# Fourth chunk's weights added to the third's on GpSimd for two of four heads, in the first attention of a decoder's second layer

### Which function is being tuned?

```python
# x: (2, 512, 256), H = 16 heads, D = 32
q = jnp.einsum('bsc,hcd->bhsd', xn, wq)
k = jnp.einsum('btc,hcd->bhtd', yn, wk)
v = jnp.einsum('btc,hcd->bhtd', yn, wv)
a = jax.nn.softmax(jnp.einsum('bhsd,bhtd->bhst', q, k) * D ** (-0.5), axis=-1)
if causal:
    s, t = (a.shape[-2], a.shape[-1])
    mask = (jnp.arange(t)[None, :] > jnp.arange(s)[:, None]).astype(a.dtype)
    a = a * mask
o = jnp.einsum('bhst,bhtd->bhsd', a, v)
```

### What was edited?

A new function, `heads_summed`, tells how many heads of a chunk are summed with the next one. For jobs 0 to 5 of the first attention it is now two for the third chunk: GpSimd adds heads 0 and 1 of the fourth chunk's weights to the third's. The fourth chunk's `den` covers heads 2 and 3 alone (`"rest"`) and stays in the step after its chunk. The third chunk's `den` (four heads, heads 0 and 1 of them sums) moves from the step after the third chunk to three steps later, and is now the last one of its job: `settle_den` and the four parts up to `divide` come two steps later than before. The two heads' sums come at the start of the step after the fourth chunk. Where two jobs' parts meet in a step, `zip_longest` joins them. The second attention is left as it was.

```diff
@@ order
-                    if s > 2 and self.is_summed(s - 3):
+                    if s > 2 and self.heads_summed(s - 3) > 2:
                         yield "sum", (*self.step_of(s - 3), q + 2)
...
-                            turns = self.turns(den[0])
+                            turns = [a + b for a, b in itertools.zip_longest(turns, self.turns(den[0]), fillvalue=[])]
@@
+    def heads_summed(self, step):
+
+        n, c = self.step_of(step)
+        i, count, last = self.chunks(n).index(c), len(self.chunks(n)), len(self.jobs) - 1
+        if not self.own_den or i % 2:
+            return 0
+        if self.jobs[n].mode == "upper":
+            return (4 if n < last else 0) if i == 0 else 2 if n < last - 1 else 0
+        return 4 if i < count - 2 or n < last else 0
+
     def is_summed(self, step):
-
-        n, c = self.step_of(step)
-        i, count = self.chunks(n).index(c), len(self.chunks(n))
-        if not self.own_den or i % 2:
-            return False
-        return i == 0 and n < len(self.jobs) - 1 if self.jobs[n].mode == "upper" else i < count - 2 or n < len(self.jobs) - 1
+        return self.heads_summed(step) > 0
@@ dens_of
-        if self.own_den and step > 0 and self.has(step - 1) and not self.is_summed(step - 1) and not (step > 1 and self.is_summed(step - 2)):
-            dens.append((*self.step_of(step - 1), "all"))
+        if self.own_den and step > 0 and self.has(step - 1) and not self.is_summed(step - 1):
+            summed = self.heads_summed(step - 2) if step > 1 else 0
+            if summed < 4:
+                dens.append((*self.step_of(step - 1), "rest" if summed else "all"))
@@ tensor_den
-        for h in range(4):
-            if self.is_summed(s):
+        for h in range(2 if part == "rest" else 0, 4):
+            if h < self.heads_summed(s):
                 w.wait_ge(*self.summed.at(n, c, h if part == "all" else h // 2 + 2 * (part == "right")))
             t = e.matmul(ps[32 * h:32 * h + 32, 7, queries], self.k.const.ones[:, 0:32], self.weights(n, c)[:, h, queries], start=start, stop=stop)
@@ wait_weights_free
-            w.wait_ge(*self.summed.at(*self.step_of(s - 1), 3))
+            w.wait_ge(*self.summed.at(*self.step_of(s - 1), self.heads_summed(s - 1) - 1))
+            if self.heads_summed(s - 1) < 4:
+                w.wait_ge(*self.den_made.at(*self.step_of(s), "rest"))
```

More of the change, by code:

```diff
@@ L1 @@
+import itertools
 import math
@@ L1481, in dens_of @@
             dens.append((*self.step_of(step - 4), "right" if self.by_halves(self.step_of(step - 4)[0]) else "all"))
-        if self.own_den and step > 0 and self.has(step - 1) and not self.is_summed(step - 1) and not (step > 1 and self.is_summed(step - 2)):
-            dens.append((*self.step_of(step - 1), "all"))
+        if self.own_den and step > 0 and self.has(step - 1) and not self.is_summed(step - 1):
+            summed = self.heads_summed(step - 2) if step > 1 else 0
+            if summed < 4:
+                dens.append((*self.step_of(step - 1), "rest" if summed else "all"))
         return dens
-    DEN_QUERIES = {"left": slice(0, S // 2), "right": slice(S // 2, S), "all": slice(0, S)}
+    DEN_QUERIES = {"left": slice(0, S // 2), "right": slice(S // 2, S), "all": slice(0, S), "rest": slice(0, S)}
     def by_halves(self, n):
```

### Where does the old version spend its time?

One profiled execution on the slowest core, in us unless ns is written; L12 is line 12 of the kernel. 1 busy time (PEld: TensorE's weight loads), 2 busy tenths in 40 slices (PEclk: granted clock), 3 DMA queues, 4 the chain that ended last, 5 costly groups with the idle time before them and its releaser, 6 DMA issues.

```text
span 1451.5 us, 24824 instructions
## 1 busy us (share of the span) xinstructions
PE 1394.6 (96%) x9902; PEld 801.1 (55%) x9902; DVE 837.1 (58%) x1736; ACT 762.2 (53%) x1161; POOL 576.1 (40%) x629
## 2 busy tenths in 40 slices
PE   8999999999999999999999999999999999999997
PEld 5577863333333257887653443654344443768996
DVE  3288637668999746225763775337788882223321
ACT  4544325666676656333254777442688886333330
POOL 3043225233333441731021575501688887506111
PEclk9999999999999999999999999999999999999999
DMA  7000000000110027871400000503000001662100
GB/s 231 1 1 1 1 12 1 8 9 16 52 32 22 8 94 248 298 240 61 43 23 0 9 25 24 164 26 137 1 9 13 13 9 46 241 217 92 54 10 9
DMA packets 81761, 90.85 MB, mean 63 GB/s; under 512 B 31921, under 2 KB 65677, under 8 KB 80494
## 3 DMA queue, kind: packets, MB, share of 16 engines
q1 hardware_dynamic: 78734, 83.01, 18.4%
q0 software_dynamic: 2912, 6.26, 1.2%
HBM read 67.92 MB, written 21.48 MB: 62 GB/s over the span
## 4 chain that ended last, share of the span: by engine, by line
PE 81%; DVE 7%; POOL 5%; ACT 3%; issue 2%; DMA 1%; SPq 0%; POOLq 0%; DVEq 0%; ACTq 0%
PE psum L1712 12%; PE psum L1731 10%; PE psum L1676 6%; PE psum L4126 5%; PE psum L736 4%; PE psum L3387 4%; PE psum L3378 4%; PE psum L1928 3%; PE psum L1754 3%; PE psum L4137 3%; PE psum L3356 2%; PE psum L724 2%; PE psum L751 2%; PE psum L1962 2%; PE psum L794 2%
## 5 line engine op out<-in xcount | busy, mean ns | idle before, releaser
L1841 DVE TENSOR_REDUCE a_nm<-psum 128x1 f32<-128x512 f32 x302 | 199.1, 686 | 91.0 <-PE psum L1676 86.1
L1841 DVE TENSOR_REDUCE xa_nm<-psum 128x1 f32<-128x512 f32 x256 | 161.8, 682 | 49.6 <-PE psum L1676 44.0
L1766 ACT ACTIVATE xn<-psum 128x1024 f32<-128x1024 f32 (+1 forms) x96 | 86.2, 949 | 51.0 <-PE psum L1712 51.0
L1766 ACT ACTIVATE a_w<-psum 128x1024 f32<-128x1024 f32 x86 | 83.4, 1021 | 18.9 <-PE psum L1712 18.5
L1766 ACT ACTIVATE xa_w<-psum 128x1024 f32<-128x1024 f32 (+2 forms) x96 | 79.7, 885 | 19.6 <-PE psum L1712 19.4
L1712 PE MATMUL psum<-a2qT,a2kT 32*128 32x512 f32 x512 | 85.8, 595 | 0.0
L1676 PE MATMUL psum<-a2kr,a2qr 32*128 32x512 bf16 x256 | 66.8, 389 | 6.5 <-DVE a_nm L1841 5.8
L1676 PE MATMUL psum<-xa_ckr,xa_cqr 32*128 32x512 bf16 x256 | 65.7, 382 | 1.7 <-POOL xa_ckr L1975 1.0
L1708 PE MATMUL psum<-a_mrow,onesb 2*128 2x512 bf16 x384 | 62.5, 385 | 0.6 <-ACT a2w L1766 0.3
L1773 ACT ACTIVATE a_kept<-psum 128x512 f32<-128x512 f32 x82 | 49.3, 601 | 23.4 <-PE psum L1676 22.7
L670 POOL TENSOR_SCALAR pf_kdd<-pf_kdd 128x1024 f32<-128x1024 f32 x8 | 22.2, 2773 | 98.1 <-ACT pf_kdd L841 98.1
(11 more groups left out here) (591 smaller groups left out, 3447.5 us busy)
## 6 DMA issues: line engine op xcount, KB each, us to landing
mo_w<-in_L_ffn_W SPq DMA_DIRECT2D x14, 1024.0 KB, 7.9
sw_wv<-in_L_ffn_w_v SPq DMA_DIRECT2D x4, 2048.0 KB, 19.0
scratch_a2v<-co_stages SPq DMA_DIRECT2D x16, 256.0 KB, 3.1
scratch_a2k<-co_stages SPq DMA_DIRECT2D x16, 256.0 KB, 5.7
a2kT<-scratch_a2k SPq DMA_DIRECT2D x8, 512.0 KB, 8.1
a2v<-scratch_a2v SPq DMA_DIRECT2D x4, 1024.0 KB, 12.0
sw_wp<-in_L_ffn_w_proj SPq DMA_DIRECT2D x4, 1024.0 KB, 19.6
a_raw<-scratch_a_dens SPq DMA_DIRECT2D x56, 64.0 KB, 2.1
```

The lines of the kernel that those rows point to most:

```text
L1766: e.activation(self.weights(n, c)[:, 2 * jj:2 * jj + 2, lo:S], ps[:, pr:pr + 2, lo:S], ACT.Exp, scale=self.scale).then_inc(*self.weighed.m ...
L1841: e.tensor_reduce(self.nm[n % 3][:, q, part, h:h + 1], view, AX.X, ALU.max, negate=True).then_inc(*self.max_taken.mark(*i))
```

### How fast was the old version?

| what | value |
|---|---|
| median of 3 runs | 1458.06 us (1454.08, 1458.06, 1461.87) |
| profiled execution: its own time, its span | 1453.48 us, 1451.5 us |
| TensorE matmul busy | 1394.6 us, 96% |
| VectorE busy | 837.1 us, 58% |
| ScalarE busy | 762.2 us, 53% |
| GpSimd busy | 576.1 us, 40% |
| the first attention's steps, 804 to 912 us of the span: TensorE, VectorE, ScalarE, GpSimd busy | 100.9, 68.3, 79.6, 67.5 us of 108 |
| chain of work that ended last: TensorE, VectorE, GpSimd | 81%, 7%, 5% |

### What was predicted before the run?

TensorE was taken to bound the first attention, busy 14.77 of 16 us. Later cuts (6.5 us) and the uncovered copy (perhaps 0.4 us a job), less shrinking waits, were taken as 6 us: 1464 us, 8 in 10 between 1457 and 1470.

### Did it help?

The kernel now needs 1.1% more time.

The changed kernel takes 1473.87 us in the median of ten runs (1468.26 to 1475.35), the kernel before 1457.14 us beside it: 16.7 us more, a ratio of 1.0113 with a 95% interval of 1.0094 to 1.0133. The profiled execution took 1472.87 us, with a span of 1471.1 us.

The account below looks back on a forecast made before the run.

Parts of the forecast that it names:

- the halved denominator gives nothing back: First attention, fourth chunk: two heads still take the four heads' 0.86 us on TensorE, whose sum stays unchanged.
- GpSimd gets about 15.7 us more work: First attention: two more sums a job, 2.62 us, six times; GpSimd goes from about 9 to nearly 12 us a job.
- the moved multiplication makes the fourth chunk's cut late in five jobs: Multiplication by the inverse (1.29 us) precedes two sums; TensorE's 0.26 us wait grows about 1.3 us a job, 6.5 us.
- 0.4 us a job on the moved denominator: In the first attention the moved denominator no longer covers the copy of the row maxima, perhaps 0.4 us a job.
- other waits shrink while TensorE stands still: First attention: other waits shrink during TensorE's longer waits, no size given for this; 6 us more taken in all.
- The way to the other side: Strongest way to not slower: two heads take 0.43 us, six times; GpSimd's delays fit the slack before each diagonal product.

### Why the prediction had the direction right and the size wrong

The forecast was 1464 us, between 1457 and 1470; measured were 1473.87 us, 16.7 us over the kernel before where some 6 had been forecast. The largest chance, 0.53, stood on a change within 0.5%; slower by more than that had 0.40.

**Main cause.** In the changed kernel the multiplication by the inverse, two steps later than before, stands in GpSimd's order between the third chunk's cut and the two sums ahead of the fourth chunk's cut. That cut comes late, and TensorE waits 1.8 to 2.3 us for it in five jobs: 11.4 us of waiting for cuts in the stage, 2.6 us before. Behind three of these waits TensorE's clock falls as well. From the third to the last diagonal product of the stage the profiled executions took 101.1 us before and 113.5 us after, and 108.4 us in the changed kernel with four of the five waits filled with work that keeps the clock up: 7.3 us for the late cuts, 5.1 us for the clock. Moving that multiplication alone two steps later in the kernel before brought 9.8 us of waiting and 1467.86 us, 11.8 us too many; moving it one step further on in the changed kernel, behind the cut, brought 1456.47 us, a ratio of 1.0009 (0.9984 to 1.0034) to the kernel before. That run has all the sums and the moved denominators, so that neither loses measurable time by itself.

**That the halved denominator gives nothing back: right.** The denominator for two heads took 0.96 us up to the next matmul, that for four heads before the change 0.97 us. The four heads run side by side, eight instructions of about 0.6 us within 1.04 us, and four instructions for two heads took 1.03 us. The Trainium skill lists, in "TensorEngine Tiling (Array Packing)", "Available Configurations", four tiles for an array cut into 128 rows by 32 columns. The trace agrees with four at a time.

**That GpSimd gets about 15.7 us more work: right, and no loss by itself.** Its busy time grew by 15.3 us. With the twelve sums alone added to the kernel before, the time was 1456.82 us and the wait for cuts stayed at 2.6 us.

**That the moved multiplication makes the fourth chunk's cut late in five jobs: right in mechanism, mis-sized.** Forecast was 1.3 us more in each, 6.5 us; measured were 8.8 us. With the multiplication alone moved, the wait in the job that was looked at is 1.70 us, against 0.26 us: 1.44 us more, near the forecast. In the full change it is 2.04 us, though this product follows the one before it by the same time (5.29 us, and 5.27 us with the multiplication alone moved): the denominator that stood ahead of it is gone, and TensorE arrives sooner. The forecast had put 0.4 us a job on the moved denominator, as time not covered during a copy of the row maxima; here it came as a longer wait for the cut.

**That other waits shrink while TensorE stands still, so that 6 us remain in all: this step failed, for the sum has no term for the clock.** The waits alone came out near the forecast. Waits for VectorE's row maxima fell from 3.2 to 1.6 us ahead of the maxima's matmuls and rose from 1.0 to 1.4 us ahead of their transposes, a credit of 1.2 us against the 8.8 us; with the waits filled, 7.3 us remained. The rest is a debt that the forecast did not have. Behind three of the five long waits in the profiled execution the granted clock went to 0.50, 1.2 GHz, and the two denominators up to the next matmul took 3.53 us, where the same pair behind a wait without a fall took 1.83 us. That is 1.7 us for each fall, 5.1 us for three, and 5.1 us is also what the filled waits saved in this stretch. Together, 8.8 less 1.2 and 5.1 more, it makes 12.7 us; the stretch grew by 12.4 us, and the whole stage by 13.6 us, with a fall of the clock at its start that has no long wait ahead of it. With the multiplication alone moved, 7.2 us more waiting and four such falls make 14.0 us, and the stretch grew by 13.9 us.

The Trainium skill tells of this in "TensorE: Matmul & The Clock Gate", "HAM oscillation — how this bites in real kernels", of waits for transfers: the array is throttled again in the wait, and the work behind it starts cold. The trace agrees behind three of the five waits, with 3.53 against 1.83 us; here they are waits for GpSimd.

The medians are less plain than the stage. With the waits filled the median was 1471.22 us against 1473.06 us for the change beside it, and their intervals overlap; so the 5 us that the clock costs are shown in the traces of single executions, and not in the medians. Some 3 us of the 16.7 lie outside the stage. A later stretch at 1.2 GHz (near 1000 to 1060 us, there in every profiled execution) varies between executions by more than that: with the multiplication moved one step further the profiled execution spent as long in the attention as the kernel before, and its span was 1463.1 us against 1451.5 us. Whether the change lengthens that stretch was not tried, and where those 3 us come from stays open.

**The way to the other side,** two heads in half the time and GpSimd's delays in the slack, failed in its first half: two heads take the full time. The second half came true only when the multiplication stood behind the cut.

### What carries over to other kernels?

When a piece of work is moved in the order of one engine, look first at what it now stands ahead of: here 1.3 us of work in each of five jobs, ahead of a cut that TensorE already waited for, cost 11.8 us, and 15.3 us of work in free places cost nothing that was measured. A wait of TensorE is to be priced with the clock that may fall behind it, here 1.7 us for a fall. And leaving out two of four heads that run side by side saved nothing: 0.96 us against 0.97 us.

### What did the runs show of the hardware?

In two profiled executions of the change three of five waits of 1.8 to 2.3 us were followed by some microseconds at 1.2 GHz and the others were not, and it was not the same three in both: a wait of 2.04 us passed without a fall in one and had a fall behind it in the other. With the multiplication alone moved, four waits of 1.69 to 1.70 us were each followed by a fall, and one of 1.87 us was not. In the kernel before the longest wait for a cut was 1.1 us, and the clock did not fall in this stage. With eight matmuls of constants in the wait (1.90 us of work in each), the clock stayed at 1.00 behind all four waits so filled. TensorE's mean granted clock over an execution, 0.984 to 0.994 for the kernel before on one chip, orders its times nearly by itself: 1452.21 us at 0.994, 1462.52 us at 0.984.
